# Third normalisation of a fused MetaFormer forward pass, computed with tokens on partitions

## The diff under test

The state before layer 0's experts is turned to tokens on partitions during the second and third Sinkhorn iterations (eight transposes, two evictions by ScalarE into `rstd`, read as `old_t`). When the expert sums are ready, VectorE scales them and adds the old state in one instruction for each tile of 128 tokens, which also accumulates the tile's sum over channels. The squares of the centred state are accumulated by ScalarE for six tiles and by VectorE for two; ScalarE makes the inverse roots as 128 x 4 columns in place of 128 x 512. VectorE normalises tile by tile into `img_t`, TensorE turns `img_t` into `xn`, and the keys follow those transposes. The new state itself is turned to channels later and evicted by ScalarE. The 4 + 3 + 5 products of zeros in this stretch become 18 + 1. The semaphore list, which names the new signals, is left out below.

```diff
--- before.py
+++ after.py
@@ -77,6 +77,7 @@
+ACT_TOKENS = 6
...
@@ -192,6 +193,9 @@
         pick_w, pick_s, cnt = piece(64), piece(64), piece(8)
         kmx, kbias, kes, krs = [piece(4, KK) for _ in range(4)]
         st = piece(4)
+        sums, squares, lessmean, token_rstd = [piece(8) for _ in range(4)]
+        state_t = sq.rearrange("p (t c) -> p t c", c=C)
+        old_t = rstd.rearrange("p (t c) -> p t c", c=C)
         pool4, wpool, gate4 = piece(4), piece(12), piece(4)
         lg, lg2, ew, oh1, oh2, wgt, rem, tops, pair, m8 = [piece(64) for _ in range(9)] + [piece(8)]
         half_wf, rest_wf, half_b, half_scale = [piece(1) for _ in range(4)]
@@ -242,7 +246,7 @@
             return t[:, b, 1:1 + SIDE, 1:1 + SIDE]
 
         def seq(n, h):
-            return 2 * n + h + 1 if n < 4 else 4 * (n // 2) + 2 * h + n % 2 + 1
+            return 2 * n + h + 1 if n < 2 else 2 * n + h - 1 if n < 4 else 4 * (n // 2) + 2 * h + n % 2 - 1
 
         def center_bank(n, h):
             return h if n < 3 else 6
@@ -647,7 +651,14 @@
                 pe.matmul(bank(5, cols=64), k("ones"), plan, start=True, stop=True).then_inc(s["sink_sum"], 1)
                 expert_rows(2 * it)
                 expert_rows(2 * it + 1)
+                if it in (1, 2):
+                    g = it - 1
+                    pe.wait_ge(s["normed"], 4)
+                    for t in range(4 * g, 4 * g + 4):
+                        last = pe.transpose(bank(2 + g, cols=C, first=t % 4 * C), x[:, t * C:(t + 1) * C], ident)
+                    last.then_inc(s["tokens_turned"], 1)
             pe.wait_ge(s["sink_in"], 9)
+            pe.wait_ge(s["tokens_kept"], 2)
             for t in range(TT):
                 last = pe.transpose(bank(2 + t // 4, E, C, t % 4 * C), plan[:, t * E:(t + 1) * E], ident)
             last.then_inc(s["plan_turned"], 1)
@@ -665,25 +676,29 @@
                 pe.matmul(bank(0), ident, wb[:, 0:4, e * C:(e + 1) * C], start=(e == 0), stop=(e == E - 1))
                 last = pe.matmul(bank(1, cols=C), ident, wb[:, 4, e * C:(e + 1) * C], start=(e == 0), stop=(e == E - 1))
             last.then_inc(s["gated_sum"], 1)
-            keep_clock(4, 5)
-            for t in range(TT):
-                if t % 4 == 0:
-                    pe.wait_ge(s["combined"], 1 + t // 2)
-                last = pe.transpose(bank(6 + t // 4, cols=C, first=t % 4 * C), sq[:, t * C:(t + 1) * C], ident)
-                if t % 4 == 3:
-                    last.then_inc(s["combined_turned"], 1)
-
-
-            keep_clock(3, 5)
-            norm(2)
-            keep_clock(5, 7)
-            for h in range(2):
-                pe.wait_ge(s["normed"], 5 + h)
+            def turn_norm(h):
+                pe.wait_ge(s["img_ready"], h + 1)
+                for t in range(4 * h, 4 * h + 4):
+                    last = pe.transpose(bank(6 + h, cols=C, first=t % 4 * C), img_t[:, t, :], ident)
+                last.then_inc(s["norm_turned"], 1)
+
+            def turn_state(h):
+                for t in range(4 * h, 4 * h + 4):
+                    last = pe.transpose(bank(1 + h, cols=C, first=t % 4 * C), state_t[:, t, :], ident)
+                last.then_inc(s["x2_turned"], 1)
+
+            def keys(h):
+                pe.wait_ge(s["norm_kept_dve" if h else "norm_kept_act"], 1)
                 pe.matmul(bank(4 + h, KK), p("K_w"), half(xn, h), start=True, stop=True).then_inc(s["keys_done"], 1)
-            for t in range(TT):
-                last = pe.transpose(bank(6 + t // 4, cols=C, first=t % 4 * C), xn[:, t * C:(t + 1) * C], ident)
-                if t % 4 == 3:
-                    last.then_inc(s["img_turned"], 1)
+
+            keep_clock(18, 5)
+            turn_norm(0)
+            turn_state(0)
+            keep_clock(1, 3)
+            turn_norm(1)
+            keys(0)
+            keys(1)
+            turn_state(1)
 
             def img_pieces(*numbers):
                 for n in numbers:
@@ -694,8 +709,6 @@
                         ins.then_inc(s["img_freq"], 1)
 
             for t in range(TT):
-                if t == 4:
-                    pe.wait_ge(s["img_ready_act"], 1)
                 last = pe.matmul(bank(3 if t < 4 else 6, cols=C, first=t % 4 * C), xn[:, t * C:(t + 1) * C], p("conv0_w"),
                                  start=True, stop=True)
                 if t % 4 == 3:
@@ -705,9 +718,9 @@
                 last = pe.matmul(bank(4, cols=KK, first=t * KK), keye[:, t * C:(t + 1) * C], key_d[:, t // 2, :],
                                  start=True, stop=True)
             last.then_inc(s["key_turned"], 1)
-            pe.wait_ge(s["img_ready_dve"], 1)
             pe.wait_ge(s["dft_loaded"], 64)
             img_pieces(0)
+            pe.wait_ge(s["x2_ready"], 2)
             pe.wait_ge(s["key_ready"], 1)
             pe.wait_ge(s["first_kept_act"], 1)
             pe.wait_ge(s["first_kept_dve"], 1)
@@ -1060,6 +1073,11 @@
                 act.wait_ge(s["expert_out"], n + 1)
                 t, g = divmod(n, 2)
                 act.activation(wb[:, t, g * 512:(g + 1) * 512], bank([0, 1, 6, 7][n % 4]), ACT.Copy).then_inc(s["expert_kept"], 1)
+                if n in (3, 5):
+                    i = (n - 3) // 2
+                    act.wait_ge(s["normed"], 4)
+                    act.wait_ge(s["tokens_turned"], i + 1)
+                    act.activation(half(rstd, i), bank(2 + i), ACT.Copy).then_inc(s["tokens_kept"], 1)
             act.wait_ge(s["expert_kept"], 2 * TT)
             act.wait_ge(s["gate_ready"], 1)
             for e in range(E):
@@ -1068,15 +1086,32 @@
                     last = act.activation(y, y, ACT.Copy, scale=gate[:, t * E + e:t * E + e + 1])
                 last.then_inc(s["gated"], 1)
 
-            norm(2)
+            for h in range(2):
+                for t in range(4 * h, min(4 * h + 4, ACT_TOKENS)):
+                    act.wait_ge(s["tokens_ready"], t + 1)
+                    act.activation(xn[:, t * C:(t + 1) * C], state_t[:, t, :], ACT.Square, bias=sums[:, t:t + 1], scale=-float(C),
+                                   accum_out=squares[:, t:t + 1]).then_inc(s["tokens_squared"], 1)
+                part = slice(4 * h, 4 * h + 4)
+                act.wait_ge(s["tokens_squared"], t + 1)
+                if h:
+                    act.wait_ge(s["tokens_ready"], TT + 1)
+                act.activation(token_rstd[:, part], squares[:, part], ACT.Ln, bias=k("eps6"),
+                               scale=1.0 / C ** 3).then_inc(s["act_step"], 1)
+                act.wait_ge(s["act_step"], h + 1)
+                act.activation(token_rstd[:, part], token_rstd[:, part], ACT.Exp, scale=-0.5).then_inc(s["tokens_rstd"], 1)
+            act.wait_ge(s["norm_turned"], 1)
+            act.activation(half(xn, 0), bank(6), ACT.Copy).then_inc(s["norm_kept_act"], 1)
+            def keep_state(h):
+                act.wait_ge(s["x2_turned"], h + 1)
+                act.activation(half(x, h), bank(1 + h), ACT.Copy).then_inc(s["x2_ready"], 1)
+
+            keep_state(0)
             for b in range(B):
                 if b % 2 == 0:
                     act.wait_ge(s["key_max"], b // 2 + 1)
                 act.activation(keye[:, b * PIX:(b + 1) * PIX], bank(4 + b // 2, KK, PIX, b % 2 * PIX), ACT.Exp,
                                bias=kbias[:, b:b + 1], accum_out=kes[:, b:b + 1]).then_inc(s["key_exp"], 1)
-                if b == 1:
-                    act.wait_ge(s["img_turned"], 1)
-                    act.activation(img_t[:, 0:4, :].rearrange("p t c -> p (t c)"), bank(6), ACT.Copy).then_inc(s["img_ready_act"], 1)
+            keep_state(1)
             act.wait_ge(s["first_layer"], 1)
             act.activation(img_w[:, 0:4, :].rearrange("p t c -> p (t c)"), bank(3), ACT.Copy).then_inc(s["first_kept_act"], 1)
             for q in range(XF):
@@ -1085,8 +1120,8 @@
                 if q == 0:
 
                     act.wait_ge(s["stat_sum"], 2)
-                    act.activation(st, bank(7, cols=B, first=B), ACT.Ln, bias=k("eps5"), scale=1.0 / (C * KK)).then_inc(s["filt_rstd_ln"], 1)
-                    act.wait_ge(s["filt_rstd_ln"], 1)
+                    act.activation(st, bank(7, cols=B, first=B), ACT.Ln, bias=k("eps5"), scale=1.0 / (C * KK)).then_inc(s["act_step"], 1)
+                    act.wait_ge(s["act_step"], 3)
                     act.activation(st, st, ACT.Exp, scale=-0.5).then_inc(s["filt_rstd"], 1)
 
             def hidden(n, f):
@@ -1403,20 +1438,28 @@
             step(dve.tensor_reduce(r8, tiles(pick_s), AX.X, ALU.add), 2)
             step(dve.reciprocal(r8b, cnt))
             step(dve.tensor_tensor(r8, r8, r8b, ALU.mult))
-            sqt = sq.rearrange("p (t c) -> p t c", c=C)
             dve.wait_ge(s["gated_sum"], 1)
-            dve.tensor_tensor(sqt[:, 0:4, :], bank(0).rearrange("p (t c) -> p t c", c=C), over(r8[:, 0:4], C),
-                              ALU.mult).then_inc(s["combined"], 1)
```

(40 more changed lines are left out.)

## The computation

```python
def _ln_c(v, eps=1e-06):                 # the third norm of the program
    m = jnp.mean(v, axis=1, keepdims=True)
    s = jnp.var(v, axis=1, keepdims=True)
    return (v - m) / jnp.sqrt(s + eps)

def _L1_conv_ref(x, K_w, K_b, conv0_w, ...):
    query = x.reshape(b, c, hw)
    key = jnp.einsum('bchw,oc->bohw', x, K_w) + K_b[None, :, None, None]
    key = jax.nn.softmax(key.reshape(b, kk, hw).transpose(0, 2, 1), axis=1)
    filters = jnp.einsum('bcn,bnk->bck', query, key).reshape(b, c, k, k)
    filters = jnp.einsum('bcij,oc->boij', filters, conv0_w) + conv0_b[None, :, None, None]
    ...                                  # norm of the filters, relu, conv1_w; then a 7x7 depthwise convolution

x = x + _L0_conv_ref(_ln_c(x), ...)
t = _to_tokens(x)
t = t + _L0_ffn_ref(_ln_t(t), L0_ffn_gate_w, L0_ffn_experts)   # out[token] = share-weighted sum of 8 experts' rows
x = _from_tokens(t, x)
x = x + _L1_conv_ref(_ln_c(x), L1_conv_K_w, L1_conv_K_b, ...)
...                                      # layers 1 (experts), 2 and 3
```

## Baseline

| | us |
|---|---|
| median of 3 runs | 394.35 (392.34 to 394.79) |
| the profiled execution's own time | 392.55 |
| its span in the trace | 390.6 |
| busy in the span: TensorE / ScalarE / VectorE / GpSimd | 375.9 / 290.1 / 259.5 / 156.0 |
| granted TensorE clock, mean | 0.998 |

### Profiler output for the unedited kernel

One profiled execution on the slowest core, in us unless ns is written; L12 is line 12 of the kernel. 1 busy time (PEld: TensorE's weight loads), 2 busy tenths in 40 slices (PEclk: granted clock), 3 DMA queues, 4 the chain that ended last, 5 costly groups with the idle time before them and its releaser, 6 DMA issues.

```text
span 390.6 us, 5157 instructions
## 1 busy us (share of the span) xinstructions
PE 375.9 (96%) x1666; PEld 274.5 (70%) x1670; DVE 259.5 (66%) x572; ACT 290.1 (74%) x517; POOL 156.0 (40%) x135
## 2 busy tenths in 40 slices
PE   8999999999999999999999999999999999998995
PEld 3688876455567777887777677877777767666783
DVE  0745666945435864785875986758957497677776
ACT  3552456935206778978889889999899998899783
POOL 5413000930298175123575772211233366342244
PEclk9999999999999999999999999999999999999999
DMA  7960000000000145604010030152040112220242
GB/s 246 450 209 1 2 1 2 0 0 2 1 0 0 48 129 216 258 3 134 29 48 5 3 109 27 32 185 80 13 125 29 28 27 77 61 78 3 65 127 82
DMA packets 11020, 28.64 MB, mean 73 GB/s; under 512 B 1247, under 2 KB 2527, under 8 KB 10737
## 3 DMA queue, kind: packets, MB, share of 16 engines
q1 hardware_dynamic: 10992, 28.31, 22.0%
HBM read 27.69 MB, written 0.62 MB: 72 GB/s over the span
## 4 chain that ended last, share of the span: by engine, by line
PE 69%; ACT 17%; DVE 10%; issue 3%; POOLq 0%; POOL 0%; DVEq 0%
PE ps L443 17%; PE ps L444 16%; PE ps L445 16%; ACT hidh L1101 4%; ACT ps L1102 4%; PE ps L450 3%; ACT wb L1068 3%; PE ps L753 2%; PE ps L455 2%; DVE hidl L1476 2%; PE ps L466 1%; ACT rstd L982 1%; ACT rstd L984 1%; PE ps L544 1%; PE ps L647 1%
## 5 line engine op out<-in xcount | busy, mean ns | idle before, releaser
L1476 DVE TENSOR_TENSOR hidl<-ps,hidh 128x512 fp32r<-128x512 f32 x160 | 108.5, 687 | 50.5 <-ACT ps L1102 49.1
L411 POOL TENSOR_TENSOR x<-x,parts 128x512 f32<-128x512 f32 x43 | 56.1, 1304 | 146.8 <-DVE parts L1486 95.7
L443 PE MATMUL ps<-xh,wh_all 128*128 128x512 f32 x160 | 74.2, 464 | 2.2 <-DVE hidl L1476 1.7
L1101 ACT ACTIVATE hidh<-ps,par 128x512 fp32r<-128x512 f32 x96 | 68.1, 710 | 10.4 <-PE ps L445 8.6
L443 PE MATMUL ps<-hidh,wh_all 128*128 128x512 f32 (+1 forms) x162 | 64.2, 396 | 3.0 <-DVE hidl L1476 2.8
L1102 ACT ACTIVATE ps<-ps,par 128x512 f32<-128x512 f32 x96 | 65.3, 680 | 0.0
L444 PE MATMUL ps<-xh,wl_all 128*128 128x512 f32 x160 | 63.4, 396 | 0.0
L444 PE MATMUL ps<-hidh,wl_all 128*128 128x512 f32 (+1 forms) x162 | 63.4, 391 | 0.0
L445 PE MATMUL ps<-hidl,wh_all 128*128 128x512 f32 (+1 forms) x162 | 63.2, 390 | 0.0
L445 PE MATMUL ps<-xl,wh_all 128*128 128x512 f32 x160 | 63.0, 393 | 0.0
L401 POOL TENSOR_TENSOR wl_all<-wa,wh_all 128x512 fp32r<-128x512 f32 x40 | 51.2, 1296 | 3.5
(11 more groups left out here) (261 smaller groups left out, 581.7 us busy)
## 6 DMA issues: line engine op xcount, KB each, us to landing
scores_all<-rows_scratch SPq DMA_DIRECT2D x48, 256.0 KB, 3.4
wa<-in_moe SPq DMA_DIRECT2D x2, 4096.0 KB, 15.4
wa<-in_moe SPq DMA_DIRECT2D x1, 2048.0 KB, 9.1
dft_o<-in_dft_o SPq DMA_DIRECT2D x1, 640.0 KB
w<-in_w_out SPq DMA_DIRECT2D x1, 576.0 KB, 7.4
cst<-in_consts SPq DMA_DIRECT2D x1, 512.5 KB, 6.4
x<-in_x SPq DMA_DIRECT2D x2, 256.0 KB, 3.0
we<-in_w_experts SPq DMA_DIRECT2D x1, 512.0 KB, 8.2
```

The lines of the kernel that those rows point to most:

```text
L411: pool.tensor_tensor(half(x, h), half(x, h), parts[:, n % 2, :], ALU.add).then_inc(s["state_added"], 1)
L443: pe.matmul(o, wh, xhi, start=start, stop=False)
L1101: act.activation(hidh[:, n % 2, f, :], sums, func, bias=bias).then_inc(s["hidden_hi_act"], 1)
L1476: dve.tensor_tensor(hidl[:, n % 2, f, :], bank(sums_bank(n, f)), f32(hidh[:, n % 2, f, :]), ALU.subtract).then_inc(s["hidden_lo"], 1)
```

## Forecast, written ahead of the run

With no engine full, a chain of hand-offs was taken to bound the kernel: 1.5 us less there, up to 0.4 from the softmax, 0.8 back, net about 1.1 off 394.35, predicting 393.2 us, range 391.0 to 395.3.

## Measured

Run time went down by 0.58%.

The kernel takes 391.06 us (median of 22 runs, 388.56 to 393.80) against 394.15 us before (22 runs, 391.64 to 396.90). The ratio is 0.9942, with a 95% interval of 0.9918 to 0.9967: about 2.3 us, or 0.6%, faster. The medians themselves lie 3.1 us apart and the means of the same executions 2.5 us, because the executions of each kernel fall into groups and a median jumps between them; the ratio is the figure used here.

What follows compares the result with a forecast made beforehand.

Steps and rivals of the forecast that it cites:

- A chain of 7.2 us in place of 8.7: From the expert sums' first scaling to the keys' first maximum, the new, mostly VectorE chain takes 7.2 us, 1.5 less.
- The additions: On the new chain, eight VectorE additions at 0.3 us each, 2.4 us in all.
- the means, squares and scaling: On the new chain, the means, two squares and their scaling take 1.1 us.
- the normalising passes: On the new chain, eight VectorE normalising passes at 0.26 us each, 2.1 us in all.
- What follows: End of the new chain: last four transposes 0.6 us, the copy after them 0.7, hand-offs 0.3.
- Up to 0.4 us more, from an eviction less inside the softmax: In the softmax, one eviction fewer between its exponentials saves up to 0.4 us.
- 0.8 us lost again to the eight transposes added to two Sinkhorn iterations: On TensorE, four transposes of about 0.6 us lengthen each of two Sinkhorn iterations by about 0.4 us, 0.8 back.
- A net gain of 1.1 us: Whole kernel: about 1.1 us saved in 394.35 after the chain's saving, the softmax's and the transposes' cost.
- The forecast's strongest rival: On VectorE, each accumulating pass costs a 0.2 us read; ten add 2 us, kernel 395.3 us; no separate chance given.

## Review

### Why the prediction came out right, and which of its terms did not

The main cause of the shorter time is the shorter chain of hand-offs. Before, the expert sums went through nine steps over 128 x 512 columns (scale, turn, add, centre, square, mean, logarithm, exponential, product) ahead of the keys. Now VectorE adds and sums tile by tile, the roots are 128 x 4 columns, and the centre and mean products on TensorE are gone. From VectorE's first pass on the expert sums to the start of the key transposes (the softmaxed keys, turned on TensorE) the profile has 12.98 us before (82.08 to 95.06) and 11.19 us after (82.23 to 93.42), 1.79 us less. That this time reaches the end was shown, in the kernel with TensorE's two new waits filled, by making VectorE's eight normalising passes twice: the key transposes moved 2.0 us and the time 1.9 us. That TensorE's own work does not bound the first part of this stretch was shown by taking 14 of its 18 zero products away: the first transposes of the normalised state started 4.41 us after VectorE's first pass, against 4.42 with all 18. Behind them TensorE's products are on the path too: where the clock fell to half in that same run, the key transposes came 1.4 us later.

Point by point:

- **A chain of 7.2 us in place of 8.7, from VectorE's first pass on the expert sums to the keys' first maximum.** It measured 7.19 us. The additions took 2.3 us (2.4 forecast), the means, squares and scaling about 1.0 (1.1), and the normalising passes 2.14 (2.1). What follows took 1.80 us for 1.6 forecast, and there the hit is in part luck, as the forecast had the path wrong. It put the last four transposes, VectorE's copy after them (0.7) and hand-offs (0.3) on it and left out the keys' own product on TensorE. In the trace TensorE begins the keys' products at 88.33 us, beside the copy (88.43 to 89.12), and the maximum begins at 89.42, after 0.30 us of waiting for TensorE; in the chain of waits these products take 1.0 us.
- **Up to 0.4 us more, from an eviction less inside the softmax.** From the keys' first maximum to the key transposes it is 4.00 us in place of 4.27, so 0.27.
- **0.8 us lost again to the eight transposes added to two Sinkhorn iterations.** This term was mis-sized. The iterations became 0.05 us longer each, 0.1 in all. The forecast put the full 0.6 us of four transposes behind the last expert product and let the column sums wait for all of it. In the trace the transposes begin at 55.53 us, 0.1 us before the record of the last expert product ends, the column sums' weights load at 55.86 beside them, and the sums begin at 55.97, against 55.75 before when the same iteration ran 0.07 us earlier in the trace. What the transposes delayed, the sums' shorter record (0.33 us for 0.43) mostly gave back.
- **A net gain of 1.1 us.** With the last two terms at their measured sizes the same sum gives 1.5 + 0.3 - 0.1 = 1.7 us. The measured 2.3 us (ratio 0.9942, 0.9918 to 0.9967) is twice the forecast. That the kernel's median of 391.06 us stayed inside the forecast's range of 391.0 to 395.3 is luck: 11 of its 22 executions lie below 391.0, and ten of the others carry a loss at TensorE's clock that the forecast did not price (the last point below).
- **The forecast's strongest rival, a longer time by 0.2 us on VectorE for each read of an accumulator.** It did not come: VectorE's read took 0.08 us and lay beside the next pass, and accumulating passes of 128 x 128 started 0.27 us apart.
- **What the forecast left out: TensorE's clock.** It priced no fall. After waits of 0.64 us (for the first normalised tiles) and 0.80 us (for the softmax's diagonal) the granted clock stood at 0.50, which is 1.2 GHz of 2.4, for 6.83 us, and the profiled execution lost 2.6 us there: 1.64 us ahead at the key transposes, it was 0.95 us behind at the products with the last filter weights (105.68 against 104.73; the filter products alone went from 1.72 to 3.28 us). The Trainium skill, in "TensorE: Matmul & The Clock Gate", "Part 1: The HAM clock gate", says that this gate has just these two rates, and that the lower one is the default, which activity lifts. The trace agrees on the two rates: its clock record holds no level but 1.00 and 0.50. Filling both waits with zero products kept the clock at 1.0 in three runs of four, at 0.996 in the fourth, and gave 389.91 us. The 18 products of the change do what they are for, since with 4 of them the kernel took 393.81 us and every run had the lower clock; but they leave those two waits open.

The 2.3 us of the result is therefore a mixture. At a mean granted clock of 0.997 or more the kernel before took 391.85 to 392.66 us and the changed one 388.56 to 389.64, about 3 us less; with the clock at 0.986 to 0.990 the medians are 394.4 and 393.5 us, about 0.9 less. By these groups the lower clock costs the kernel before about 2 us and the changed one about 4, of which its one profiled execution, the least slow of the ten, shows 2.6.

Not all of the 3 us is the chain's. About 0.35 us of it lies in the last 8 us of the program, which the change does not touch: VectorE's last scaling starts 0.45 us after GpSimd's last addition in the trace before (386.24 to 386.69) and 0.10 us after it in the trace after (386.84 to 386.94). That is no chance of one execution, as it is 0.45 us too in the kernel before with its wait filled, and 0.09 or 0.10 in the four variants of the changed kernel. The time outside the span fell by 0.2 us (392.55 less 390.6 against 392.65 less 390.9). For neither was a cause found, and about 0.7 us of the 3 has no place in the traces. Single traces are no finer than that: in the seven of them VectorE's first pass on the expert sums starts at 81.30 to 82.23 us, going along with the program's first four products on the state, which begin at 4.27 or 4.28 us and take 2.02 to 3.39 us.

### What to carry to other kernels

Where a stretch is a chain of hand-offs between engines that each wait, count the passes on the chain and shorten those: here 14 products on TensorE, off the chain, gave nothing back when they were taken away. When TensorE is left waiting by a shorter chain, look at the granted clock in the windows behind it and over several executions, and fill the waits that are left; here that brought the median from 391.06 to 389.91 us, about two thirds of the chain's own saving, though the intervals of the two ratios overlap (0.9918 to 0.9967 and 0.9892 to 0.9952). Price work that is put into a gap by the start that it delays, and not by its own duration: here 0.6 us of transposes cost 0.05.

### What the runs showed of the hardware that was not expected

With two waits of 0.64 and 0.80 us left open, the mean granted clock was lower (0.986 to 0.995) in 13 of 22 executions, and in the other 9 the same program kept it at 0.998 or more. The kernel before, with a wait of 0.27 us ahead of its key transposes, had a clock of 0.990 or less in 19 of 32 executions; with 2 zero products in that wait no run of ten had a mean clock under 0.996. VectorE's read of its accumulator (0.08 us, beside the next pass) costs less than ScalarE's (0.19 us): VectorE's accumulating passes of 128 x 128 started 0.27 us apart and its normalising passes, which do not accumulate, 0.26; ScalarE's accumulating squares of 128 x 128 started 0.39 us apart, and its gating passes of the same size, which do not accumulate, 0.30 (35 in 10.35 us).
